# First group's loads among the stores, and more row scores in two rounds of an attention layer

## The chip, the cores and the metric

The kernel runs on one core of a Trainium2 chip. Its engines are TensorE (PE in the rows, with its weight loads as PEld), VectorE (DVE), ScalarE (ACT), GpSimd (POOL) and SyncE (SP); a DMA that SP or ACT issues stands as SPq or ACTq. The metric is the device time of one execution in microseconds (us). Lower is better.

## The reference, cut to what matters

The input `x` is [4, 1024, 128] in f32. An attention layer with 16 heads of 8 columns is followed by a mixture of 8 experts; each adds its input back.

```python
y = layernorm(layernorm(x), w, b)                  # over the last axis
q, k, v = y @ wq, y @ wk, y @ wv                   # 16 heads of 8 columns
scores = q @ k.T / sqrt(8) + causal                # [4, 16, 1024, 1024], -inf above the diagonal
attn = softmax(scores) @ v
x = x + layernorm(x) + attn @ wo
x = x + layernorm(x) + mixture_of_experts(layernorm(x))
```

The change touches the projections and the attention; the mixture (from about 640 us on) is not touched.

## The kernel before, in words

**prepare** makes q, k and v. Its work comes in 8 halves `e` of 512 tokens, two for each of the four batches `b`. For each half PE transposes and multiplies, ACT copies the products out of PSUM (`copies(e)`, L503 to L517), and VectorE (`split_q`) and GpSimd (`split_k`) split each of q and k into three bf16 parts, so that bf16 matmuls give f32 accuracy. SP stores a half to DRAM with three DMAs (`store(e)`, L314 to L322): the parts of q, the parts of k, and the values. The buffers of the halves are three slots, `e % 3`, and `copies(e)` waits until the store of half `e - 3` has landed (semaphores `s_st[n]`, 48 more for every store). So the last copies, of half 7, wait for store 4.

**The loads of a group.** Attention works on 16 groups of 4 heads, four groups per batch. `load_group(eng, b, g)` (L140 to L151) brings one in with seven DMAs: for each of three parts one of q (QS, broadcast three times) and one of k (KS), 192 KB each, with an outer dimension of 3 and rows of 8 KB; then the values (VS, 236 KB in short rows). Group 0 is loaded by ACT at the end of prepare (L536 to L539), after its last copies: it waits for the constants (`s_init`) and for stores 0 and 1, which hold batch 0. Groups 1 and 2 are loaded by SP as the first thing in the attention's block, each later group `i + 3` at the start of group `i`. A block of code on all engines ends before the next begins.

**attention** needs for each group two kinds of score matmuls. Row scores (`row_piece`, L692) have tokens on the rows; VectorE takes each row's maximum from them (`maxima`, L819 and L823). Column scores (`col`, L735) are the same scores turned, with the negated maximum added inside the matmul; ACT takes their exponential (`exps`, L781), and PE multiplies by the values (`values`, L749). The maxima reach the matmul by a detour: GpSimd splits them, PE turns them (`turn`, L697), ACT copies them (`mrow`, L791), and SP writes them into QS with three small DMAs (`load_maxima`, L609), which stand in SP's order behind the loads of groups 1 and 2.

Each group has 12 rounds `k` (NR = 12), one for each block of 128 keys in each half of 512 queries; in round k PE does the value products of k and the column scores of round k + 2 (AHEAD = 2), head by head. Rounds 3 and 11 end a half of the queries: there ACT first copies the output out of PSUM (`evac`, L785), and then does its exps. ACT's exps free one of three column buffers (COLS = 3); the fourth column score of a round waits for the round's first exp.

Row scores run ahead by up to a group and three quarters. They go through four buffers (ROWS = 4), a ring: row score n waits until entry n - 4 is done. Beside row scores the ring holds `turn` and `out` (the output, turned by PE at L703 for VectorE to scale). A part of the ring, 85 entries, runs before the first round of group 0 (with the first column scores laid in from entry 70 on); this stretch is paced by VectorE.

**What sets the order.** `attention_plan` (L63 to L104) writes the ring out by hand. Each slot (round k, head h) has a cost: the columns of the column scores plus a share of the value products, (2, 1, 0, 1) by head. Row scores are dealt into the slots so that the columns done keep in step with the cost spent. A group has 48 row scores, 12 to a head, each of 128 to 512 columns, 18432 columns in all.

Of the kernel before, what the change touches and what calls it, by code (L numbers as in the profile page):

```python
# [13 lines left out]
PARTS = 3  # L14
# [4 lines left out]
AHEAD = 2  # L19
LEAD = 3  # L20
SHARES = (2, 1, 0, 1)
BEFORE_TURN = 12
ROWS = 4
COLS = 3
BUFS = 4
SLOTS = 3


def attention_rounds(S):
# [33 lines left out]
def attention_plan(rounds, units, groups, HG):  # L63

    NR, NU = len(rounds), len(units)
    lead = LEAD * NU // HG

    def rows(j, u0, u1):
        return [("row", j, u) for u in range(u0, u1)] if j < groups else []

    ring = rows(0, 0, NU) + rows(1, 0, BEFORE_TURN) + [("turn", 0)] + rows(1, BEFORE_TURN, lead)
    slots = {None: range(len(ring))}
    ends = [max(k for k, r in enumerate(rounds) if r[0] == qh) for qh in range(2)]
    cost = []
    for k in range(NR):
        for h in range(HG):
            pv = rounds[(k + 1) % NR if h == HG - 1 else k][3]
            cost.append(rounds[(k + AHEAD) % NR][3] + pv * SHARES[h])
    whole, total = sum(cost), sum(unit_width(u) for u in units)
    for i in range(groups):  # L80
        work = rows(i + 1, lead, NU) + rows(i + 2, 0, BEFORE_TURN)
        work += [("turn", i + 1)] * (i + 1 < groups) + rows(i + 2, BEFORE_TURN, lead)
        spent, done, at = 0, 0, 0
        for k in range(NR):
            for h in range(HG):
                begin = len(ring)
                if i > 0 and (k, h) == (1, 2):
                    ring.append(("out", i - 1, 1))
                if (k, h) == (ends[0] + 2, 2):
                    ring.append(("out", i, 0))  # L90
                spent += cost[HG * k + h]
                while at < len(work):
                    need = unit_width(units[work[at][2]]) if work[at][0] == "row" else 0
                    if (done + need / 2) * whole > spent * total:
                        break
                    ring.append(work[at])
                    done += need
                    at += 1
                if (k, h) == (NR - 1, HG - 1):
                    ring += work[at:]  # L100
                slots[i, k, h] = range(begin, len(ring))
    slots["end"] = range(len(ring), len(ring) + 1)
    ring.append(("out", groups - 1, 1))
    return ring, slots  # L104


def build(nc, x, ln_w, ln_b, wq, wk, wv, wo, rw, rb, w1, b1, w2, b2, sw1, sb1, sw2, sb2, out):


    B, S, D = x.shape  # L110
    H, _, HD = wq.shape
    HG = 4
# [7 lines left out]
    VW = HD + 1  # L120
    VWIN = (HG - 1) * VW + 32
    VALL = (H - HG) * VW + VWIN
    ROW = 2 * D + 1
    STORES = 3
# [5 lines left out]
    rounds = attention_rounds(S)  # L130
    units = row_units(T, HG)
    ring, slots = attention_plan(rounds, units, B * G, HG)
    NR, NU = len(rounds), len(units)
    diag = [r for r, (qh, kt, q0, n) in enumerate(rounds) if kt * P == q0]

    qd = nc.dram_tensor("q_parts", [B, PARTS, P, S], BF16).ap()
    kd = nc.dram_tensor("k_parts", [B, PARTS, P, S], BF16).ap()
    vd = nc.dram_tensor("v_columns", [B, P, T, VALL], F32).ap()

    def load_group(sp, b, g):  # L140

        own = slice(g * HG * HD, (g + 1) * HG * HD)
        for i in range(PARTS):

            at = slice(i * PARTS * HD, (i + 1) * PARTS * HD)
            q_i = qd[b, i, own, :].rearrange("(e h) t -> e (h t)", h=HG)
            sp.dma_start(QS[at, g].rearrange("p h t -> p (h t)"),
                         q_i.unsqueeze(0).broadcast_to([PARTS, HD, HG * S])).then_inc(s_ld[g], 16)
            sp.dma_start(KS[at, g].rearrange("p h t -> p (h t)"),
                         kd[b, :, own, :].rearrange("j (e h) t -> j e (h t)", h=HG)).then_inc(s_ld[g], 16)  # L150
        sp.dma_start(VS[:, g], vd[b, :, :, g * HG * VW:g * HG * VW + VWIN]).then_inc(s_ld[g], 16)  # L151

    with ExitStack() as ctx:
        def sb(name, shape, dt=F32):
# [20 lines left out]
        QS = sb_attention("QS", [P, G, HG, S], BF16)  # L175
# [21 lines left out]
                pool.memset(empty[:, 2 * D:].bitcast(U32), N).then_inc(s_empty, 1)  # L197

        common = dict(locals())
        prepare(nc, sem, load_group, common)  # L200
        attention(nc, sem, load_group, common)
        attention_bufs.close()
        with ExitStack() as late:
# [42 lines left out]
    eng.sem_inc(passed, 1)  # L246


def prepare(nc, sem, load_group, L):

    (x, ln_w, ln_b, wq, wk, wv, tokens, own_scale, own_offset, ident, psum, qd, kd, vd, KS, causal, s_init, s_st) = (
        L[n] for n in "x ln_w ln_b wq wk wv tokens own_scale own_offset ident psum qd kd vd KS causal s_init s_st".split())
# [14 lines left out]
    with ExitStack() as ctx:  # L267
# [40 lines left out]
        with nc.Block() as block:  # L308
            @block.sync
            def _(sp):  # L310
# [3 lines left out]
                def store(e):  # L314
                    b, u = divmod(e, 2)
                    n = e % SLOTS
                    for a, dst in ((0, qd), (1, kd)):
                        sp.wait_ge(s_parts[a], e + 1)
                        sp.dma_start(dst[b, :, :, u * W:(u + 1) * W].rearrange("i p t -> p i t"),
                                     parts[:, n, a]).then_inc(s_st[n], 16)  # L320
                    sp.wait_ge(s_vw, e + 1)
                    sp.dma_start(vd[b, :, u * CH:(u + 1) * CH, :], vwin[:, n]).then_inc(s_st[n], 16)  # L322
# [6 lines left out]
                    load_tokens(b)  # L329
                for e in range(HALVES):  # L330
                    store(e)

            @block.gpsimd
            def _(pool):
# [144 lines left out]
            def _(act):  # L479
# [53 lines left out]
                        normalise(b + 1)  # L533
                    copies(2 * b + 1)

                act.wait_ge(s_init, 3)  # L536
                for u in range(2):
                    act.wait_ge(s_st[u], 16 * STORES)
                load_group(act, 0, 0)  # L539


def attention(nc, sem, load, L):
# [886 lines left out]
```

## Time and profile before

| what | us |
|---|---|
| median of 3 runs | 808.95 |
| lowest, highest | 799.28, 814.84 |
| profiled execution, its own time | 805.85 |
| its span in the profile | 804.1 |
| PE busy in the span | 679.8 |
| VectorE busy | 524.4 |
| ScalarE busy | 451.4 |
| first row score of the attention starts | 87.94 |
| last output copied by ScalarE starts | 613.90 |

Times of rows are from the span's start. A row of the timeline has start, duration, engine, line and operation, and in brackets how long the engine was idle before it and what ended that. Matmul ends are modelled, so the distance of two starts says more about PE's pace than a duration.

### The profile page before, as it was taken

To read this page: it belongs to the slowest core of one execution; us is meant where nothing else is said; L and a number is where in the kernel's file an instruction comes from. 1 tells how busy PE (TensorE), PEld (TensorE's weight loads), DVE (VectorE), ACT (ScalarE), POOL (GpSimd) and SP (SyncE) were. 2 spreads that over 40 slices of the span, in tenths; PEclk is the share of its full clock that TensorE was granted. 3 is DMA by queue.
4 is the path that set the end of the run, shared out by engine and by line. 5 is a ranking of instruction groups with operands and counts; after the bars stand their busy time and mean duration, and the time that the engine had idled before them with its cause. 6 is when DMAs were issued, how large, how long until landed. Compare 5 with 4: busy or idle time off the path is not lost. (4 is left out here: it accounts for less than half of the span.)

```text
span 804.1 us, 13301 instructions
## 1 busy us (share of the span) xinstructions
PE 679.8 (85%) x4212; PEld 307.4 (38%) x4212; DVE 524.4 (65%) x1733; ACT 451.4 (56%) x1009; POOL 220.9 (27%) x337
## 2 busy tenths in 40 slices
PE   3570589999999999999999999999787799959983
PEld 2340123333333333333333333333124667745763
DVE  5841597688888888888888888888101857211322
ACT  3770004576776776776776776677674553324340
POOL 4662001122222222222122123123112002751444
PEclk9885555799999999999999999999977869998997
DMA  6454211010210210210210110100522401444430
GB/s 115 168 189 156 97 54 42 33 48 31 69 54 27 67 54 25 68 55 29 65 57 29 61 59 28 59 2 3 163 54 57 105 1 47 144 137 129 137 106 23
DMA packets 67219, 57.23 MB, mean 71 GB/s; under 512 B 33681, under 2 KB 61074, under 8 KB 64848
## 3 DMA queue, kind: packets, MB, share of 16 engines
q1 hardware_dynamic: 57150, 46.73, 19.3%
q0 software_dynamic: 2560, 6.03, 2.0%
q10 hardware_dynamic: 7442, 3.66, 1.8%
q8 instruction: 32, 0.52, 0.3%
q14 instruction: 35, 0.29, 0.1%
HBM read 34.65 MB, written 21.64 MB: 70 GB/s over the span
## 5 line engine op out<-in xcount | busy, mean ns | idle before, releaser
L781 ACT ACTIVATE probs<-psum 128x512 f32<-128x512 f32 (+3 forms) x768 | 327.7, 503 | 150.6 <-PE psum L735 147.2
L692 PE MATMUL psum<-KS,QS 72*128 72x512 bf16 (+3 forms) x768 | 241.1, 352 | 38.3 <-DMA VS<-v_columns 28.9
L819 DVE CUSTOM_DVE_ANT_0 psum<-psum,causal 128x128 f32<-128x128 f32 (+3 forms) x512 | 245.6, 504 | 35.1 <-PE psum L692 34.7
L735 PE MATMUL psum<-QS,KS 75*128 75x512 bf16 (+3 forms) x768 | 243.5, 341 | 18.4 <-ACT probs L781 17.0
L823 DVE TENSOR_REDUCE cand<-psum 128x1 f32<-128x512 f32 x256 | 175.8, 687 | 52.1 <-PE psum L692 51.0
L749 PE MATMUL psum<-probs,VS 128*32 128x512 f32 (+3 forms) x1536 | 170.9, 518 | 0.6 <-POOL probs L655 0.6
L655 POOL TENSOR_SCALAR_AFFINE_SELECT probs<-probs 128x512 f32<-128x512 f32 x128 | 81.2, 634 | 319.7 <-ACT probs L781 319.7
L735 PEld LDWEIGHTS psum<-QS,KS 75*128 75x128 bf16 x768 | 73.9, 99 | 220.0 <-ACT probs L781 165.1
L692 PEld LDWEIGHTS psum<-KS,QS 72*128 72x128 bf16 x768 | 76.0, 100 | 100.0 <-issue 31.2
L819 DVE DVE_READ_ACCUMULATOR2_ANT cand<- 128x1 f32 x512 | 72.5, 142 | 0.0
L749 PEld LDWEIGHTS psum<-probs,VS 128*32 128x32 f32 x1536 | 30.8, 110 | 52.3 <-issue 45.2
L1159 POOL DMA_INDIRECT sorted_rows<-rowbuf,slot x32 | 31.5, 985 | 68.3 <-DVE slot L1382 58.8
L1394 DVE TENSOR_TENSOR res<-xs,psum 128x128 f32<-128x128 f32 x32 | 9.2, 288 | 56.0 <-PE psum L1237 56.0
L1169 POOL DMA_INDIRECT out_dram<-res,xs x32 | 31.6, 986 | 46.4 <-DVE res L1396 39.1
L836 DVE RECIPROCAL rden<-psum 128x16 f32<-128x16 f32 x32 | 8.1, 253 | 49.3 <-PE psum L703 49.3
L791 ACT ACTIVATE mrow<-psum 96x128 bf16<-96x128 bf16 x16 | 4.2, 265 | 59.5 <-PE psum L697 59.5
L640 POOL CAST negm<-negmax 128x32 bf16<-128x32 f32 x16 | 3.4, 209 | 102.3 <-DVE negmax L828 102.3
L1237 PEld LDWEIGHTS psum<-w_s,hid 128*128 128x128 f32 x256 | 29.7, 192 | 3.3 <-issue 3.3
L1181 PE MATMUL psum<-xnT,sw_s 128*128 (+1 forms) x64 | 29.7, 618 | 0.9 <-ACTq L1260 0.9
L1181 PE MATMUL psum<-xsT,w_s 128*128 128x512 f32 x64 | 30.5, 620 | 0.0
L1188 PEld LDWEIGHTS psum<-sw_s,hid 128*128 128x128 f32 x256 | 29.2, 192 | 1.5 <-issue 1.4
L1237 PE MATMUL psum<-w_s,hid 128*128 128x128 f32 x256 | 29.7, 275 | 0.0
(160 smaller groups left out, 555.0 us busy)
## 6 DMA issues: line engine op xcount, KB each, us to landing
QS<-q_parts SPq DMA_DIRECT2D x45, 192.0 KB
KS<-k_parts SPq DMA_DIRECT2D x45, 192.0 KB
sorted_rows<-empty SPq DMA_DIRECT2D x1, 4112.0 KB, 16.8
w_s<-in_L_ffn_w_dram SPq DMA_DIRECT2D x16, 256.0 KB, 3.7
VS<-v_columns SPq DMA_DIRECT2D x15, 236.0 KB
q_parts<-parts SPq DMA_DIRECT2D x8, 384.0 KB, 2.6
k_parts<-parts SPq DMA_DIRECT2D x8, 384.0 KB, 3.0
v_columns<-vwin SPq DMA_DIRECT2D x8, 334.0 KB, 3.5
```

The lines of the kernel that those rows point to most:

```text
L655: pool.affine_select(out=tri, in_=tri, compare_op=ALU.is_ge, fill=0.0, base=0, pattern=[[0, HG], [1, P]], channel_multiplier=-1).then_inc( ...
L692: pe.matmul(psum[:, buf, 0:n], QS[0:STACK, g, h, qt * P:(qt + 1) * P], KS[0:STACK, g, h, c * 512:c * 512 + n], start=True, stop=True).then ...
L735: pe.matmul(cols[c % COLS][:, 0:n], KS[0:STACK + PARTS, g, h, kt * P:(kt + 1) * P], QS[0:STACK + PARTS, g, h, q0:q0 + n], start=True, stop ...
L749: last = pe.matmul(outs[32 * h:32 * h + 32, q0 - qh * HQ:HQ], VS[:, g, kt, h * VW:h * VW + 32], probs[:, R % 4, h, 0:n], start=(kt == 0), ...
L781: act.activation(probs[:, R % 4, h, 0:n], cols[(R * HG + h) % COLS][:, 0:n], ACT.Exp).then_inc(s_exp, 1)
L819: dve.tensor_tensor_reduce(tile, tile, causal[:, 512 - n:], 1.0, MASKED, ALU.add, ALU.max, cand[:, j % 2, qt, h, 0:1]).then_inc(s_max, 1)
L823: dve.reduce_max(cand[:, j % 2, qt, h, 1:2], tile, AX.X).then_inc(s_max, 1)
L1159: pool.indirect_dma_start(out=sorted_rows, out_offset=bass.IndirectOffsetOnAxis(ap=slot[:, t:t + 1], axis=0), in_=rowbuf[:].rearrange("p b ...
L1169: pool.indirect_dma_start(out=out.rearrange("b s d -> (b s) d"), out_offset=bass.IndirectOffsetOnAxis(ap=xs[:, v, t, 2 * D:].bitcast(U32), ...
L1181: pe.matmul(psum[:, c], w[:, c * P:(c + 1) * P], x, start=True, stop=True).then_inc(s_h, 1)
L1188: last = pe.matmul(psum[:, 4 + u, t * P:(t + 1) * P], hid[:, u, c, t * P:(t + 1) * P], w[:, c], start=(c == 0), stop=(c == FC - 1))
L1237: last = pe.matmul(psum[:, 4 + q % 2, 0:P], hid[:, u, c, t * P:(t + 1) * P], w2_s[:, v, c], start=(c == 0), stop=(c == FC - 1))
```

## The change

It does two things. The first group's loads move from ACT, after its last copies, to SP: part 0 behind store 3, part 1 behind store 4, part 2 behind store 5, the values behind store 6. `load_group` is split in two helpers for that; the other groups' loads are as before. And the planner counts 300 columns more for each of the four slots of rounds 3 and 11 (`ends`), in which ACT copies an output, so that more row scores are dealt there and fewer elsewhere.

```diff
+COPY_OUT = 300
+FIRST_LOAD = 3
...
             pv = rounds[(k + 1) % NR if h == HG - 1 else k][3]
-            cost.append(rounds[(k + AHEAD) % NR][3] + pv * SHARES[h])
+            cost.append(rounds[(k + AHEAD) % NR][3] + pv * SHARES[h] + (COPY_OUT if k in ends else 0))
...
+    def load_part(sp, b, g, i):
+        own = slice(g * HG * HD, (g + 1) * HG * HD)
+        at = slice(i * PARTS * HD, (i + 1) * PARTS * HD)
+        q_i = qd[b, i, own, :].rearrange("(e h) t -> e (h t)", h=HG)
+        sp.dma_start(QS[at, g].rearrange("p h t -> p (h t)"),
+                     q_i.unsqueeze(0).broadcast_to([PARTS, HD, HG * S])).then_inc(s_ld[g], 16)
+        sp.dma_start(KS[at, g].rearrange("p h t -> p (h t)"),
+                     kd[b, :, own, :].rearrange("j (e h) t -> j e (h t)", h=HG)).then_inc(s_ld[g], 16)
+    def load_values(sp, b, g):
+        sp.dma_start(VS[:, g], vd[b, :, :, g * HG * VW:g * HG * VW + VWIN]).then_inc(s_ld[g], 16)
...
                 for e in range(HALVES):
                     store(e)
+                    if e == FIRST_LOAD:
+                        sp.wait_ge(s_init, 3)
+                        for u in range(2):
+                            sp.wait_ge(s_st[u], 16 * STORES)
+                    if FIRST_LOAD <= e < FIRST_LOAD + PARTS:
+                        load_part(sp, 0, 0, e - FIRST_LOAD)
+                    if e == FIRST_LOAD + PARTS:
+                        load_values(sp, 0, 0)
...
-                act.wait_ge(s_init, 3)
-                for u in range(2):
-                    act.wait_ge(s_st[u], 16 * STORES)
-                load_group(act, 0, 0)
```

## Rows read from the trace of the kernel before

**Rows 1.** The page's 40 equal slices of the span, 20.1 us each, in tenths.
```profile
PE   3570589999999999999999999999787799959983
DVE  5841597688888888888888888888101857211322
PEclk9885555799999999999999999999977869998997
```
**Rows 2.** Waits of 50 to 120 us: total, times, longest.
```profile
PE psum L692 <- DMA VS<-v_columns: 28.9, 1, 28.9
```
**Rows 3.** Timeline, 43 to 122 us: DMA issues and what starts behind them.
```profile
43.52 0.48 SPq L322 DMA_DIRECT2D v_columns<-vwin  x1
...
45.47 0.36 SPq L319 DMA_DIRECT2D q_parts<-parts  x1
...
57.39 0.60 ACT L513 ACTIVATE full<-psum 128x512 f32<-128x512 f32 x1 [0.20 <-DVE parts L421]
...
59.14 1.32 ACTq L147 DMA_DIRECT2D QS<-q_parts  x1
...
64.10 0.61 ACTq L151 DMA_DIRECT2D VS<-v_columns  x1
...
67.01 2.36 SPq L147 DMA_DIRECT2D QS<-q_parts  x1
...
70.17 6.72 SPq L147 DMA_DIRECT2D QS<-q_parts  x1
...
87.94 1.23 PE L692 MATMUL psum<-KS,QS 72*128 72x512 bf16 x4 [28.92 <-DMA VS<-v_columns]
...
117.28 1.87 SPq L609 DMA_DIRECT2D QS<-mrow  x3
...
121.06 0.63 PE L735 MATMUL psum<-QS,KS 75*128 75x512 bf16 x1
```
**Rows 4.** Windows: length, PE, PEld, DVE, ACT, POOL busy, clock, DMA share, GB/s.
```profile
74.00:76.00 2.00, 0.00 (x0) 0.00 (x0) 0.00 (x0) 0.00 (x0) 0.00 (x0) 0.50 0.19 80
...
112.00:114.00 2.00, 1.63 (x5) 0.49 (x5) 2.00 (x10) 0.00 (x0) 0.66 (x3) 0.50 0.19 70
...
116.00:118.00 2.00, 1.58 (x5) 0.36 (x3) 2.00 (x9) 1.06 (x2) 0.00 (x0) 0.50 0.00 0
```
**Rows 5.** ACT's DMA queue from 84 to 90 us: packets, MB, share.
```profile
q10 hardware_dynamic: 35, 0.01, 0.6%
```
**Rows 6.** DMA issues of 57 to 62 us, store 6's values: KB, us to landing.
```profile
v_columns<-vwin SPq DMA_DIRECT2D x1, 334.0 KB, 15.2
```
**Rows 7.** ACT's timeline: the output copies in round 11 of two groups.
```profile
315.42 0.63 ACT L785 ACTIVATE osum<-psum 128x512 f32<-128x512 f32 x1
...
345.12 0.63 ACT L785 ACTIVATE osum<-psum 128x512 f32<-128x512 f32 x1
```
**Rows 8.** PE's timeline: round 11, and the end of round 5.
```profile
315.39 0.38 PE L692 MATMUL psum<-KS,QS 72*128 72x512 bf16 x1
315.61 0.34 PE L735 MATMUL psum<-QS,KS 75*128 75x384 bf16 x1
316.49 0.34 PE L735 MATMUL psum<-QS,KS 75*128 75x384 bf16 x1 [0.54 <-ACT probs L781]
...
331.82 0.26 PE L697 MATMUL psum<-identb,negm 128*96 128x128 bf16 x1
332.47 0.39 PE L692 MATMUL psum<-KS,QS 72*128 72x512 bf16 x1 [0.39 <-DVE cand L819]
332.79 1.07 PE L749 MATMUL psum<-probs,VS 128*32 128x512 f32 x8
```
**Rows 9.** One window of 30 us in the attention, columns as in rows 4.
```profile
315.12:345.12 30.00, 28.70 (x205) 10.49 (x203) 26.03 (x87) 21.55 (x52) 7.19 (x14) 1.00 0.16 50
```
**Rows 10.** The same stretch of a group, in group 0 and group 1, as windows.
```profile
121.00:153.00 32.00, 31.95 (x124) 10.02 (x122) 21.25 (x69) 16.33 (x33) 4.66 (x10) 0.54 0.14 45
164.00:183.00 19.00, 17.96 (x126) 6.75 (x124) 15.84 (x51) 15.00 (x34) 4.75 (x11) 1.00 0.19 59
```

More of the change, by code:

```diff
@@ L138, in build @@
     vd = nc.dram_tensor("v_columns", [B, P, T, VALL], F32).ap()
+    def load_part(sp, b, g, i):
[8 more added lines that the diff above has]
+        sp.dma_start(VS[:, g], vd[b, :, :, g * HG * VW:g * HG * VW + VWIN]).then_inc(s_ld[g], 16)
     def load_group(sp, b, g):
-        own = slice(g * HG * HD, (g + 1) * HG * HD)
         for i in range(PARTS):
[L145 to L151, printed above, removed]
+            load_part(sp, b, g, i)
+        load_values(sp, b, g)
     with ExitStack() as ctx:
@@ L199, in build @@
         common = dict(locals())
-        prepare(nc, sem, load_group, common)
+        prepare(nc, sem, load_part, load_values, common)
         attention(nc, sem, load_group, common)
@@ L246, in wait_apart, with prepare @@
     eng.sem_inc(passed, 1)
-def prepare(nc, sem, load_group, L):
+def prepare(nc, sem, load_part, load_values, L):
     (x, ln_w, ln_b, wq, wk, wv, tokens, own_scale, own_offset, ident, psum, qd, kd, vd, KS, causal, s_init, s_st) = (
```

## The prediction

> **What bounds the kernel now.** I read the page's slices first. TensorE (PE) is at 9 tenths or more from about 90 to 600 us, yet its granted clock is 5 tenths from about 60 to 140 us, and slice 4 (60 to 80 us) is empty for PE [rows 1]. The waits of the stretch 50 to 120 us name the hole: PE's first row-score matmul of the attention waited 28.9 us for the first group's values [rows 2]. The timeline of that stretch says why [rows 3]: ScalarE (ACT) issues the seven loads of group 0 only from 59.14 to 64.71, after its last copy; SyncE (SP) starts on group 1 at 67.01, behind its last store, so the new block opens there; PE starts at 87.94.
>
> The windows show what the loads run on [rows 4]: with nothing but QS and KS loads in flight the DMA share is 0.19, which is 3 engines of 16, at 80 GB/s. So one 192 KB load takes 196.6 KB / 80 GB/s = 2.5 us on three engines, six take 15 us, and I add 2 us for the values: 17 us per group. All of them meet on the same three engines, because two queues together stay at 0.19. Group 0's last packets shared them with group 1's: between 84 and 90 us ACT's queue (q10) still moved 35 packets, only 0.01 MB [rows 5]. The stores suffered as well: store 6's values took 15.2 us to land [rows 6].
>
> In the attention I read one group's period from ScalarE's timeline, 315.42 to 345.12, 29.7 us [rows 7], and then PE's waits in it [rows 8]. PE is the bound, 28.70 busy of 30.00, VectorE (DVE) is second with 26.03 [rows 9]. The few PE waits are the whole prize of the second edit.
>
> **Edit 1, the first group's loads.** Removed: seven issues on ACT, which nobody on ACT misses. Added to SP: after stores 3, 4 and 5 two issues each, after store 6 one. Seven issues took 5.57 us [rows 3], 0.8 each, so 1.6 us for a pair; the gap before store 4 is 45.47 - 44.00 = 1.5 us, so the issues push SP's later stores by nothing much. The three new waits of SP (constants and stores 0 and 1, all due long before 44 us) cost about nothing; queued behind them on SP is only store 4, which SP would not issue before 45.47.
>
> The cost is on the three engines. A store puts (384 + 384 + 334) KB on 16 engines, 70 KB each, 2.7 us at 26.5 GB/s. I take it that SP's queue is served in the order of issue, which is the worst case for what stands behind a load. From about 46 us the three engines then have: part 0 (5 us), store 4, part 1, store 5, part 2, store 6, the values (2 us): 3 x 5 + 3 x 2.7 + 2 = 25 us, so they land near 71, with 1.5 us of completion 72.5. Store 4 lands near 55.5; ACT's last copies need it at 57.39 [rows 3], so 2 us of margin hides the delay; if that cover were gone, each us more would move the block by one. A second limit is SP's own issue: with a backlog of stores and loads one issue took 6.72 us [rows 3]. Here q, k and v of store 7 are issued into such a backlog, so the block opens at perhaps 70 instead of 67. I take PE's start as 72.5, where both meet: 15.4 us earlier. Ends: 20.9 us (PE starts when the block opens today) and 6 us (two issues of 6.7 us in a row move the opening to 80).
>
> What is late next: the three engines again. They have group 1 and 2 to load, 34 us, after store 7 ends near 73.5, so until about 107.5. Today they end near 114, as the share falls to 0 after it [rows 4]. That is a gain of 7 us, not of 15. Behind them on SP's queue goes the load of the row maxima, three small DMAs that today are issued from 117.28 to 119.15 and that the first column score (PE L735, 121.06) needs. After the change they would be issued from 101.9, and are stuck behind group 2 on the three engines until about 107.5. So PE stalls about 2 us there, and its first column score comes near 108, not 105.7. Edit 1 gives 121 - 108 = 13 us. Its ends stay 20.9 and 6.
>
> A rule speaks against this placing. Rows 5 show that with loads and stores in two queues the engines took turns between them. The Trainium skill, page DMA: Bandwidth & Descriptors, section Queues, rings and completion order, says that each DMA engine round-robins between its queue rows but consumes one ring in order. By that rule a store behind a pair of loads on SP's ring waits for all 5 us of it, where it now takes turns; the trace agrees with the taking of turns and has no store behind a load to show the rest. The sum would be the same by it, for the order above already assumes it; were the stores served in turns, store 4 would land near 53 and the sum would be 0 to 2 us better. What it would do if ACT did wait is rival 2.
>
> **Edit 2, the plan.** Rounds 3 and 11 of 12 weigh 1200 more columns, so the planner's due points shift. Following the code, row columns per round 0 to 11 are today 1280, 1280, 1152, 1536, 2176, 2304, 2048, 1664, 1536, 896, 1280, 1280, and after 1280, 768, 1664, 2048, 1664, 1792, 2048, 1664, 1536, 640, 1536, 1792. The sum, 18432, is the same, so no PE or DVE work goes. What can go are waits.
> - Rounds 10 and 11: ACT does four exps of 512, the copy of 0.47 us, then the next exp, and PE's fourth column score waits for it. PE streams 512 columns in 0.22 us [rows 8], but from 315.61 to 316.49 did 0.88 us for a 384-column score (0.16): 0.7 us empty. ACT's chain fixes the length of the two rounds, so the 768 columns put in them (0.32 us) are free and leave another place.
> - Round 5: today the turned maxima go to PE at 331.82, then a row score waits for its buffer 0.39 us, and the value products start at 332.79 [rows 8]. After, that row comes behind the value products (1 us), by when DVE has freed the buffer. Saved: 0.97 less 0.13 for the turn less the row's own 0.21 and the gap before values of 0.1: 0.5 us.
> - Round 3 gets the row that round 4 loses, behind ACT's wait, so nothing is hidden there; rounds 1 and 2 swap a row. 0 us.
> - Round 4's buffer gap (0.1) goes, and round 6 may get one of up to 0.25 where three rows stand together. 0 us.
> Sum 0.8 us a group; I take 0.7, since DVE has only 4 us to spare. Full groups at full clock are 13, so 9 us. Bounds: PE's whole idle time is 1.30 us of 30 [rows 9], so at most 13 x 1.3 = 17 us; and if the denser rounds 2 and 3 (3712 columns instead of 2688) bring two DVE waits like the 0.39 one, a loss of 0.8 a group, 10 us.
>
> **Sum.** Profiled execution: span 804.1, own time 805.85. 805.85 - 13 - 9 = 784 us. The median of the runs is 808.95, 3 us above the profiled one, and they spread over 15.6 us; I forecast **785**.
>
> **Rivals.**
> 1. Only edit 1 pays: the planner's move trades ACT waits for DVE waits, or its rounding moves rows so that nothing gets hidden. For it: DVE is 87% busy and PE's waits are small; against it: the 0.39 and 0.54 us waits are real and stand just where rows move. Time 806 - 13 = 793.
> 2. Edit 1 is mostly swallowed by SP's ring: stores pile up behind loads, an issue blocks as at 70.17, the block opens near 80, and the maxima queue behind group 2. For it: rows 3 show the blocking; against it: the loads are spread with 5 to 6 us between pairs. Gain 6, with edit 2: 791; were ACT's last copies held too, 796.
> 3. Edit 1 pays more: the maxima's small DMAs slip through and PE starts at 70: gain 17, with edit 2 780.
> 4. Slower than before: PE's clock. It is at half from before the block opens until about 150 us, though PE is then busy: the same stretch of a group, first exp to maxima, took 32 us at a mean clock of 0.54 and 19 us at 1.00 [rows 10]. So a us at half clock costs 0.4 us. What lets it rise at 150 no row shows, and the change rearranges just these rounds. If the rise came 55 us of attention later than it would, that takes the 22 us back; if 110 us later, the time is 827. For it: the clock stayed low through 30 us of a full PE; against it: the first group goes through the same matmuls in nearly the same order. Price at 80 us later: +32, 816.
>
> **How the numbers follow.** Forecast case, both edits pay (777 to 791): 0.57. Rival 1: 0.15. Rival 2: 0.13. Rival 3: 0.08. Rival 4: 0.07, half of it beyond 2%. A change of 2%, 16 us, is about what a measurement of this kernel tells from none, so faster means under about 791. All of rival 3, nearly all of the forecast case and some of rival 2 lie there: faster 0.66, same 0.30, slower 0.04. The range, 773 to 801, takes rivals 1 to 3 and leaves out the extreme ends (805.85 - 20.9 - 17 = 768, and 805.85 - 6 + 10 = 810) and rival 4.
>
> **What would show it.** Right: PE's first row score at 70 to 75 us, not 88, and SP's issues of store 7 long or late; the share 0.19 until about 107; PE's first column score about 2 us later behind its neighbours than now, near 108, with VectorE idle just before; the period of a group 29.0 instead of 29.7; no DVE wait after the turned maxima; PE's wait for ACT at round 11 shorter by 0.2 to 0.3 us, the one at round 3 unchanged. Wrong: a start after 80 us, ACT waiting for a store before its last copies, a period of 29.7 or more with new waits on DVE in rounds 2 and 3, or a clock that stays at 0.50 well past 140 us.

## The result and the profile after

The changed kernel took 771.95 us in the median of 4 runs (763.52 to 780.31), the kernel before 807.27 in 4 runs beside it; the ratio is 0.9495, 95% interval 0.9401 to 0.9589. Ratios leave out slow runs, those more than 1.5% above the fastest run of the same kernel; medians keep them. I had forecast 785 with a range of 773 to 801: right in direction, too small, and just outside the range. The four runs lie in two pairs, near 763.6 and near 780.2, and the profiled execution (span 778.6) belongs to the upper pair; a second profile of the same code (experiment 3, span 763.1) shows the lower one, and sizes below come from both.

The timeline of the changed kernel from 62 to 110 us, which answers to [rows 3]:

```profile
62.28 1.71 SPq L154 DMA_DIRECT2D VS<-v_columns  x1
64.03 5.62 SPq L328 DMA_DIRECT2D q_parts<-parts  x1
69.70 0.91 SPq L328 DMA_DIRECT2D k_parts<-parts  x1
70.65 0.97 SPq L331 DMA_DIRECT2D v_columns<-vwin  x1
72.03 0.73 SPq L147 DMA_DIRECT2D QS<-q_parts  x1
...
73.58 1.22 PE L706 MATMUL psum<-KS,QS 72*128 72x512 bf16 x4 [13.51 <-DMA VS<-v_columns]
...
102.92 2.57 SPq L623 DMA_DIRECT2D QS<-mrow  x3
...
109.38 0.61 PE L749 MATMUL psum<-QS,KS 75*128 75x512 bf16 x1 [2.48 <-DMA QS<-mrow]
```

The reader is to see three things. SP's issue of store 7 blocks for 5.62 us behind the values, so the block opens at 72.0 instead of 67.0. PE's first row score starts at 73.58 instead of 87.94. And the first column score has a new wait, 2.48 us for the maxima (QS<-mrow), whose three small DMAs SP issued from 102.92 to 105.49; the score came 3.9 us behind the last of them, where in the kernel before it came 1.9 us behind (119.15 to 121.06). The windows say what stood in front of them; columns as in [rows 4]:

```profile
68.00:70.00 2.00, 0.00 (x0) 0.00 (x0) 0.00 (x0) 0.00 (x0) 0.00 (x0) 0.50 0.19 72
...
102.00:104.00 2.00, 1.46 (x4) 0.50 (x5) 2.00 (x8) 1.43 (x2) 0.00 (x0) 0.50 0.19 78
106.00:108.00 2.00, 0.90 (x2) 0.18 (x2) 2.00 (x8) 0.00 (x0) 0.00 (x0) 0.50 0.21 65
108.00:110.00 2.00, 0.62 (x2) 0.28 (x3) 0.42 (x2) 0.00 (x0) 0.00 (x0) 0.50 0.04 9
```

The share of about 0.19, three engines of 16, lasts until 108 us, and PE's row scores dry up while VectorE drains what it has.

In the groups, ScalarE's output copies of round 11, against [rows 7], and PE's round 11, the end of round 3 and the end of round 5, against [rows 8]:

```profile
180.37 0.62 ACT L799 ACTIVATE osum<-psum 128x512 f32<-128x512 f32 x1
...
208.90 0.62 ACT L799 ACTIVATE osum<-psum 128x512 f32<-128x512 f32 x1
```

```profile
180.66 0.33 PE L749 MATMUL psum<-QS,KS 75*128 75x384 bf16 x1
180.83 0.38 PE L706 MATMUL psum<-KS,QS 72*128 72x512 bf16 x1
181.43 0.34 PE L749 MATMUL psum<-QS,KS 75*128 75x384 bf16 x1 [0.23 <-ACT probs L795]
...
190.01 0.39 PE L749 MATMUL psum<-QS,KS 75*128 75x512 bf16 x1
190.23 0.44 PE L706 MATMUL psum<-KS,QS 72*128 72x128 bf16 x2
190.60 1.07 PE L763 MATMUL psum<-probs,VS 128*32 128x512 f32 x8
...
196.41 0.26 PE L711 MATMUL psum<-identb,negm 128*96 128x128 bf16 x1
196.60 1.06 PE L763 MATMUL psum<-probs,VS 128*32 128x512 f32 x8
```

The period is 28.53 us. In round 11 a 512-column row score now stands in the hole and the modelled wait fell from 0.54 to 0.23. The wait for VectorE behind the turned maxima (0.39) is gone: the value products start 0.19 us after the turn, not 0.97. And at the end of round 3, where the kernel before waited 0.33 us for ScalarE (its rows stand with experiments 5 to 7), the fourth column score (190.01) has no wait any more. A window of 29 us, against [rows 9]: PE is busy all but 0.40 us, where it had 1.30 us idle in 30.

```profile
179.00:208.00 29.00, 28.60 (x205) 10.77 (x203) 26.08 (x87) 21.82 (x54) 7.20 (x14) 1.00 0.16 51
```

Stage by stage, from the same two views (first starts on PE, output copies on ScalarE). "Group 0" is from the first column score to the group's round-11 copy, "13 groups" from there to the same copy of group 13, "last two" from there to the last copy, and "rest" from there to the end of the span. The last five columns add up to the span.

| kernel | span | first row score | first column score | group 0 | 13 groups | last two | rest |
|---|---|---|---|---|---|---|---|
| before | 804.1 | 87.9 | 121.1 | 44.9 | 388.2 | 59.7 | 190.2 |
| before, second profile | 801.4 | 92.0 | 125.2 | 36.4 | 388.2 | 62.1 | 189.5 |
| changed | 778.6 | 73.6 | 109.4 | 42.5 | 370.9 | 65.3 | 190.5 |
| changed, second profile | 763.1 | 72.3 | 108.2 | 37.8 | 370.9 | 56.2 | 189.9 |
| loads only | 782.6 | 72.9 | 108.8 | 37.0 | 386.2 | 62.7 | 188.0 |
| plan only | 793.7 | 98.3 | 131.4 | 37.7 | 372.9 | 61.3 | 190.4 |

The 13 groups are the same to 0.1 us in both profiles of a kernel. All that differs between profiles of the same code stands in the other stages.

### The profile page after: what moved, and what is told of

Same layout as the page of the kernel before. It is cut to its first block and busy times, and to the rows that moved or that the text cites. A ratio compares the mean times of both kernels' runs of the same rounds, so it can differ in the third digit from the quotient of the medians.

```text
span 778.6 us, 13301 instructions
## 1 busy us (share of the span) xinstructions
PE 684.7 (88%) x4212; PEld 315.0 (40%) x4212; DVE 521.2 (67%) x1733; ACT 453.2 (58%) x1009; POOL 220.6 (28%) x337
## 5 line engine op out<-in xcount | busy, mean ns | idle before, releaser
L706 PE MATMUL psum<-KS,QS 72*128 72x512 bf16 (+3 forms) x768 | 234.5, 352 | 17.6 <-DMA VS<-v_columns 13.5
L763 PE MATMUL psum<-probs,VS 128*32 128x512 f32 (+3 forms) x1536 | 174.2, 527 | 0.6 <-POOL probs L669 0.6
L833 DVE DVE_READ_ACCUMULATOR2_ANT cand<- 128x1 f32 x512 | 72.5, 142 | 0.0
L1251 PEld LDWEIGHTS psum<-w_s,hid 128*128 128x128 f32 x256 | 29.7, 192 | 3.3 <-issue 3.3
L1251 PE MATMUL psum<-w_s,hid 128*128 128x128 f32 x256 | 29.7, 275 | 0.0
L1202 PE MATMUL psum<-sw_s,hid 128*128 128x128 f32 x256 | 29.4, 275 | 0.0
```

The lines of the kernel that those rows point to most:

```text
L706: pe.matmul(psum[:, buf, 0:n], QS[0:STACK, g, h, qt * P:(qt + 1) * P], KS[0:STACK, g, h, c * 512:c * 512 + n], start=True, stop=True).then ...
L763: last = pe.matmul(outs[32 * h:32 * h + 32, q0 - qh * HQ:HQ], VS[:, g, kt, h * VW:h * VW + 32], probs[:, R % 4, h, 0:n], start=(kt == 0), ...
L833: dve.tensor_tensor_reduce(tile, tile, causal[:, 512 - n:], 1.0, MASKED, ALU.add, ALU.max, cand[:, j % 2, qt, h, 0:1]).then_inc(s_max, 1)
L1202: last = pe.matmul(psum[:, 4 + u, t * P:(t + 1) * P], hid[:, u, c, t * P:(t + 1) * P], w[:, c], start=(c == 0), stop=(c == FC - 1))
L1251: last = pe.matmul(psum[:, 4 + q % 2, 0:P], hid[:, u, c, t * P:(t + 1) * P], w2_s[:, v, c], start=(c == 0), stop=(c == FC - 1))
```

## The experiments

Fifteen more runs were made, three of them repeats of a kernel, each timed beside the kernel before. A first warning on what a ratio can tell: the kernel before, run under another name against itself (experiment 9), gave 1.0085, interval 1.0046 to 1.0124. So one per cent between two sets of runs is nothing, and below that I read profiles, not ratios.

**Each edit alone, the whole again, and the maxima's place (1 to 4).**

```diff
-COPY_OUT = 300
+COPY_OUT = 0
```

> The changed kernel with the planner's extra weight set to 0, so only the loads have moved. Theory: the two edits add up. PE's first row score comes at 73.6 us and its first column score at 109.4 us, as in the changed kernel (87.9 and 121.1 before), so this kernel is 11.7 us faster than before, about 795 us. The period of a group stays at 29.7 to 30.0 us. Rival: the planner's edit is worth little by itself and the clock of the first rounds makes the difference; then this kernel takes nearly the whole gain, about 775 us.

Measured: 784.86 us median, ratio 0.9656 (0.9576 to 0.9736), more gain than the theory said (795) and half way to the rival's 775. The first row score came at 72.91 and the first column score at 108.79, as expected. But group 0 took 37.0 us, at a mean clock of 0.85, where the profile before had 44.9 at 0.67 (1.00 is 2.4 GHz, 0.50 is 1.2 GHz, and what lies between is a mean of the two); and the period was 29.70 throughout, where before it alternates between 29.7 and 30.0 [rows 7 show a short one], 2 us in 13 groups. So my 11.7 us of the loads' edit was measured against one profile's start and clock.

The rows say where the alternation stands. In the kernel before, ScalarE's first exp of round 2 comes 6.75 us behind the output copy at 315.42 and 7.04 us behind the one at 345.12:

```profile
322.17 2.06 ACT L781 ACTIVATE probs<-psum 128x512 f32<-128x512 f32 x4 [0.89 <-PE psum L735]
352.16 2.06 ACT L781 ACTIVATE probs<-psum 128x512 f32<-128x512 f32 x4 [1.17 <-PE psum L735]
```

PE's column score just ahead starts 6.27 us behind the copy both times (321.69 and 351.39), so ScalarE itself starts 0.28 us later, which is the difference of the two periods. It does so in every second group of all four profiled kernels whose group 0 is loaded by ScalarE, and in none of the thirteen others. Why it does is not shown.

Experiment 2 was the kernel before plus the `COPY_OUT` term in the cost, with ACT still loading group 0.

> The kernel before with the planner's edit alone; the loads stay on ACT. Theory: PE starts at 88 us as before, the period of a group falls from 29.85 to 28.53 us, 13 times, so 17 us, and the first group gains about 1 us more: 18 us faster than before, about 789 us. By the size that I predicted (0.7 us a group) it would be 9 us faster, about 798 us. Rival (clock): the whole of what was not predicted comes from the time at half clock, then the gain of this kernel differs from run to run and has no fixed part above 9 us.

Measured: 786.47 us, ratio 0.9705 (0.9645 to 0.9764). 13 groups took 372.9 us, 15.3 less than before, with the alternation still there (28.8 and 28.5). So the gain has a fixed part above 9 us, and the rival falls. The surprise is PE's start, 98.3 us, in a kernel whose code up to there is the one before.

> The changed kernel, unchanged, for a second profile. Its runs lay near 764 and near 780 us; the profiled one at 778.6 us of span was at half clock from 534.8 to 568.9 us, in the last two groups, which took 5.6 us more than before. Theory: the two levels of its time differ by the clock alone, in the last two groups and in the first rounds; a profile of the lower level has a period of 28.53 us all the same and less time at half clock. Rival: the groups' period itself differs between the levels.

Measured: ratio 0.9484 (0.9398 to 0.9570). The theory holds: 370.9 us for the 13 groups in both profiles; group 0 took 4.7 us less and the last two groups 9.1 less than in the first. The last two groups as windows, first the changed kernel, then the same code again:

```profile
522.76:588.09 65.33, 57.88 (x316) 15.71 (x314) 11.28 (x39) 40.06 (x98) 13.27 (x23) 0.74 0.27 67
```

```profile
516.90:573.10 56.20, 47.03 (x316) 13.87 (x314) 11.28 (x39) 39.78 (x98) 13.27 (x23) 0.94 0.29 78
```

The same 316 matmuls, a mean clock of 0.74 against 0.94, and 9 us.

By the ratios the edits do not add up: 3.4 and 3.0% alone, 5.2% together. By the profiles their parts in the 13 groups do: 2.0 us (388.2 to 386.2) and 15.3 us (388.2 to 372.9) alone, 17.3 together. What is missing in the ratios stands in the stages that differ between runs of the same code, and no run splits it further.

```diff
-                for j in range(1, 3):
-                    load(sp, *divmod(j, G))
+                load(sp, *divmod(1, G))
                 ...
                 load_maxima(0)
+                load(sp, *divmod(2, G))
```

> The changed kernel, with the loads of group 2 put behind the first load of the row maxima on SP. Theory: the maxima's three small DMAs stood behind group 2's loads on three engines; without them they land 1.9 us after their issue, near 105.5 us, the wait of 2.5 us for QS<-mrow goes, the first column score comes near 107 us, and the kernel is 2 to 3 us faster than the changed one. Rival: the maxima wait for something else, and the first column score stays at 109.4 us; or group 2, now loaded from 105 to 123 us, comes too late for its first row score in round 3 of group 0 (near 127 us) and the gain is lost there.

Measured: ratio 0.9442 (0.9358 to 0.9525), not to be told from the changed kernel. The profile tells both halves. The first column score came at 106.69, 33.1 us behind the first row score as in the kernel before, and the wait for QS<-mrow is gone; so group 2's loads were what the maxima stood behind. And the rival's second half came true as well: group 2 came late for its first row score.

```profile
125.75 0.58 PE L706 MATMUL psum<-KS,QS 72*128 72x512 bf16 x1 [2.24 <-DMA VS<-v_columns]
```

The 2.5 us were given back as 2.2, 19 us later. The bound was the three engines, not the order.

**Which rounds pay (5 to 7).** The ring's order is the same in the old and the new deal; only the borders between slots move, and the columns dealt are equal at the ends of rounds 0, 2, 4 and 11. So the new borders can be taken for some rounds alone:

```diff
+    ring, slots = plan_with(rounds, units, groups, HG, 0)
+    new_ring, new_slots = plan_with(rounds, units, groups, HG, COPY_OUT)
+    for at, span in new_slots.items():
+        if isinstance(at, tuple) and at[1] in NEW_ROUNDS:
+            slots[at] = span
```

> Loads as in the changed kernel; of the planner's new deal only rounds 1 and 2 (one 512-column row score moves from round 1 to round 2; the order in the ring is the same). Theory: ScalarE's chain of exps, output copy and exp fixes the time from round 2's first column score to round 3's fourth, just as it does in rounds 10 and 11, so a row score put into round 2 is hidden: the period falls by 0.2 us or a little more, 3 to 5 us over 13 groups. As predicted (a mere swap): 0 us, period 29.7 to 30.0.

> Loads as in the changed kernel; of the planner's new deal only rounds 3 and 4 (one 512-column row score moves from the head of round 4 to the end of round 3, behind ScalarE's wait). Both theories: nothing is hidden, only the buffer gap of 0.1 us in round 4 goes: period 0.1 us shorter, 1 to 2 us in all.

> Loads as in the changed kernel; of the planner's new deal only rounds 5 to 11 (the row score behind the turned maxima goes to round 6, and 768 columns into rounds 10 and 11). Theory and prediction agree: round 5 shorter by 0.8 us, round 6 longer by 0.1, the period 0.8 to 0.9 us shorter, 11 to 12 us over 13 groups. Rival: the rounds' gains only come together with rounds 1 to 4, and the period falls by much less.

Measured: 779.88, 779.71 and 775.89 us, ratios 0.9650, 0.9623 and 0.9597 with intervals that overlap each other and that of the loads alone (0.9656). The times can't tell these kernels apart; the periods can. Output copies of round 11 of two groups in the three kernels (rounds 1 and 2, then 3 and 4, then 5 to 11):

```profile
204.61 0.63 ACT L812 ACTIVATE osum<-psum 128x512 f32<-128x512 f32 x1
...
234.10 0.63 ACT L812 ACTIVATE osum<-psum 128x512 f32<-128x512 f32 x1
```

```profile
204.94 0.63 ACT L812 ACTIVATE osum<-psum 128x512 f32<-128x512 f32 x1
...
234.50 0.63 ACT L812 ACTIVATE osum<-psum 128x512 f32<-128x512 f32 x1
```

```profile
210.27 0.62 ACT L812 ACTIVATE osum<-psum 128x512 f32<-128x512 f32 x1
...
239.15 0.62 ACT L812 ACTIVATE osum<-psum 128x512 f32<-128x512 f32 x1
```

| rounds dealt anew | period | gain on 29.70 | predicted |
|---|---|---|---|
| 1 and 2 | 29.49 | 0.21 | 0 |
| 3 and 4 | 29.57 | 0.13 | 0 |
| 5 to 11 | 28.88 | 0.82 | 0.8, taken as 0.7 |
| all | 28.53 | 1.17 | 0.7 |

The three gains add up to the whole, so the rounds act apart. The distances of ScalarE's first exps say which round changes, against the loads alone. Rounds 1 and 2 dealt anew: round 1 is 0.22 us shorter and round 2 no longer. Rounds 3 and 4: round 3 is 0.22 us longer and round 4 0.35 us shorter. Rounds 5 to 11: round 5 is 0.78 us shorter, round 6 0.13 longer, round 9 0.11 shorter, and rounds 10 and 11 take their 768 columns without growing. The rounds 1 and 2 are a mere swap, and still pay 0.21 us, the length of one 512-column score: the theory of the second chain stands. PE's timeline shows it directly. In the kernel before, ScalarE's first exp of round 2 starts at 322.17 and PE's fourth column score of round 3 at 325.27, 3.10 us apart; in the changed kernel they start at 186.91 and 190.01, 3.10 again, though a row score more lies between. The same length in rounds 10 and 11 is 313.49 to 316.49 and 178.44 to 181.43, 3.00 and 2.99. Between these two points ScalarE's chain (four exps, the copy, one exp) sets the time and PE's row scores are free. The kernel before, at the end of round 3:

```profile
324.34 0.38 PE L735 MATMUL psum<-QS,KS 75*128 75x512 bf16 x1
324.56 0.38 PE L692 MATMUL psum<-KS,QS 72*128 72x512 bf16 x1
325.27 0.39 PE L735 MATMUL psum<-QS,KS 75*128 75x512 bf16 x1 [0.33 <-ACT probs L781]
```

**The loads and the engines that carry them (8 to 10).**

```diff
-        sp.dma_start(QS[at, g]..., q_i.unsqueeze(0).broadcast_to([PARTS, HD, HG * S]))
-        sp.dma_start(KS[at, g]..., kd[b, :, own, :].rearrange("j (e h) t -> j e (h t)", h=HG))
+        for j in range(PARTS):
+            rows = slice((i * PARTS + j) * HD, (i * PARTS + j + 1) * HD)
+            sp.dma_start(QS[rows, g]..., q_i)
+            sp.dma_start(KS[rows, g]..., kd[b, j, own, :].rearrange("(e h) t -> e (h t)", h=HG))
```

> The changed kernel with each QS and KS load cut in three DMAs of 8 rows, so that the outer dimension is 8 instead of 3. Theory: a load's outer dimension sets how many DMA engines carry it; the DMA share with only such loads in flight rises from 0.19 to 0.5, a group's loads take 6 to 7 us instead of 17, group 0 has landed when the block opens, and the wait for the maxima goes. SP issues 18 DMAs of 0.7 us instead of 6 a group, which delays the stores between which they stand by up to 3 us a part, so the block opens near 72 us as now or some us later; first column score at 105 to 109 us, total 0 to 4 us faster than the changed kernel. Rival: the stores of halves 4 to 7 are held up by SP's issues, ACT's last copies wait, and the block opens after 76 us: slower than the changed kernel.

Measured: 756.12 us median, ratio 0.9338 (0.9261 to 0.9415); again in experiment 15, 759.19 us and 0.9468 (0.9373 to 0.9563). The first row score came at 69.15 us, the first column score at 102.27, with no wait for the maxima; that is 3 to 4 and 6 to 7 us earlier than in the two profiles of the changed kernel. SP's issue of store 7 took 1.94 us, not 5.62, and the block opened at 67.7 us. The traffic of groups 1 and 2 ended near 90 us instead of 108, the share falling to 0 in the second window:

```profile
88.00:90.00 2.00, 1.89 (x5) 0.52 (x5) 2.00 (x10) 0.00 (x0) 0.00 (x0) 0.50 0.12 24
90.00:92.00 2.00, 1.87 (x5) 0.41 (x4) 2.00 (x8) 0.00 (x0) 0.00 (x0) 0.50 0.00 0
```

My fear for SP was wrong: an issue of 8 rows took 0.29 us, not 0.7, so 18 cost 5.2 us a group against 4.1 for the six.

```profile
70.78 0.29 SPq L150 DMA_DIRECT2D KS<-k_parts  x1
71.12 0.29 SPq L149 DMA_DIRECT2D QS<-q_parts  x1
```

> The kernel before, unchanged, for a second profile. With the plan alone and the loads still on ACT's queue, PE started at 98.3 us and not at 87.9. Theory: where group 0's last packets share three engines packet by packet with group 1's, PE's start differs from run to run, between 88 and 98 us, and the profile from which I predicted was an early one; here the start comes late or early, and the clock rises 15 to 30 us after the first column score. Rival: the start at 98.3 us belongs to the plan's edit and this kernel starts at 88 us again.

Measured: PE's first row score at 92.04 us, after a wait of 32.0. With [rows 3] and experiment 2 that makes 87.9, 92.0 and 98.3 us for the same code, while nine profiles of kernels with the loads on SP's queue and three engines start between 72.3 and 73.6. The clock part of the expectation missed: it rose 10 us after the first column score here, not 15 to 30. ACT's queue while group 0's tail crawls, 82 to 88 us, answers to [rows 5]: 87 packets and 0.02 MB in 6 us.

```profile
q10 hardware_dynamic: 87, 0.02, 1.6%
```

```diff
+                sp.wait_ge(s_ld[0], 16 * NLD)
                 for j in range(1, 3):
                     load(sp, *divmod(j, G))
```

> The kernel before with one wait more: SP loads groups 1 and 2 only when group 0 has landed, so ACT's queue has the three engines for itself. Theory: group 0 lands 17 to 18 us after 60.3, near 78 us, and PE starts there, 10 to 20 us earlier than before; group 1 lands at 95 to 97, before its first row score at 103; group 2 and the maxima behind it land near 113, so the first column score comes near 114 us, not 121 or later: 7 us or more faster than before. Rival: the three engines are the bound whatever the order; then the start stays at 88 us or later, or what it gains is lost at the first column score.

Measured: PE's first row score at 82.78, first column score at 119.0 after a wait of 2.9 us for the maxima. The timeline has SP's first load behind the new wait and its maxima behind the backlog:

```profile
82.66 0.90 SPq L147 DMA_DIRECT2D QS<-q_parts  x1
...
112.11 2.99 SPq L609 DMA_DIRECT2D QS<-mrow  x3
```

With nothing of group 1 or 2 beside it group 0 landed 5 to 16 us earlier than in the three profiles of the order before, so taking turns did cost that. It landed 5 us later than I said, since the last stores still shared the engines, and the first column score was 2 to 12 us earlier. The time, 800.46 us and ratio 0.9923 (0.9886 to 0.9959), is no further from 1 than what the kernel before shows against itself. To wait is a poor half of the edit: with the loads among the stores the first column score comes 10 us earlier still (108.2 to 109.4).

**The clock (11 to 15).**

```diff
                 for n in slots[None]:
                     fill(n)
+                    if n < len(slots[None]) - 2 * early:
+                        pe.matmul(outs[:, 0:P], ident[:], ident[:], start=True, stop=True, skip_group_check=True)
```

> The changed kernel with a 128-column f32 matmul of the identity behind each of the 69 ring entries ahead of the first column score; its result goes to the output bank, which the first value product overwrites (work added, none left out). Theory: the clock is low in the first rounds because PE's work there, bf16 row scores paced by VectorE, did not lift it; the f32 matmuls lifted it in prepare within a few us. Then the clock rises near 80 us, the stretch from the first column score to the end of group 0 takes 33 us instead of 37 to 42, and the time is 4 to 9 us lower and differs less between runs. Rival: the clock is not a matter of what PE does in that stretch, and stays at half until after 119 us; then the added matmuls cost up to 0.25 us an entry, 10 us or more.

> The same added matmuls in the kernel whose loads run on eight engines (756 us). Theory: PE starts at 69 us as there, the clock rises within 10 us, and group 0 takes 33 instead of 35 to 42 us: 2 to 8 us faster than that kernel, 750 to 754 us. Rival as in the run with the matmuls alone: slower by up to 10 us.

Measured: 768.54 us (0.9514, 0.9429 to 0.9598) and 767.0 us (0.9495, 0.9432 to 0.9559). The first is no faster than the changed kernel. The second is slower than the eight-engine kernel's 756 and 759, as its rival said; its first column score came at 106.71 us, 35.4 us behind the first row score where it was 33.1 without the added matmuls. The windows of the first show half the theory right and the useful half wrong:

```profile
80.00:109.00 29.00, 28.20 (x185) 22.59 (x183) 28.71 (x99) 1.56 (x2) 1.12 (x5) 0.99 0.23 82
114.00:134.00 20.00, 19.89 (x81) 5.85 (x81) 12.19 (x39) 9.28 (x21) 4.33 (x10) 0.51 0.19 63
134.00:151.00 17.00, 16.95 (x117) 6.40 (x116) 14.57 (x48) 12.10 (x29) 2.54 (x4) 0.97 0.04 13
```

The added f32 matmuls did lift the clock at 80 us, to 0.99, in the stretch that VectorE paces and where nobody needs it. It fell again at 114 us, with the rounds begun, and stayed low for 20 us with PE busy 19.89 of 20. So a full clock ahead of the rounds does not stay full within them, and my theory fell. Experiment 4, which adds no work, shows the same turn inside the rounds, with the clock at 1.00, then at 0.50 again, and PE busy over nine tenths of both windows:

```profile
118.00:124.00 6.00, 5.51 (x46) 1.99 (x43) 5.07 (x18) 4.80 (x13) 2.27 (x3) 1.00 0.20 75
125.00:135.00 10.00, 9.25 (x32) 2.27 (x33) 4.29 (x13) 3.12 (x6) 1.12 (x5) 0.50 0.29 93
```

Experiments 13 and 14 add such a matmul at two heads a round in the last two groups:

```diff
+                            if (i, k) >= (GROUPS - 2, 4) and h % 2 == 0:
...
+                                pe.matmul(psum[:, ring.index(("turn", GROUPS - 1)) % ROWS, 0:P], ident[:], ident[:], ...)
```

> The changed kernel with a 128-column f32 matmul of the identity at two of four heads in every round from round 4 of group 14 on, where no row score is left; its result goes to a row-score buffer that nothing reads (work added, none left out). Theory: the clock falls in the last two groups because PE has less to do there without row scores; then these 0.2 us matmuls, for which PE has time beside the exps, keep it at full, the last two groups take 56 us in every run instead of 56 to 65, and the level near 780 us goes. Rival: the fall is not set by that work; the last two groups still take up to 65 us, or more by the added matmuls.

> The same added matmuls in the kernel whose loads run on eight engines. Theory: 753 to 756 us in every run, with none near 773. Rival: as before, runs near 773 stay, and all are 1 to 3 us slower by the added work.

> The kernel whose loads run on eight engines, unchanged, for a second profile on one chip with the two others. Theory: 753 to 758 us, the first row score at 69 to 70 us and the first column score 33.1 us behind it without a wait for the maxima. Rival: the lead of 13 us over the changed kernel was mostly clock, and it comes out at 760 or more.

Measured: 763.75 us (0.9538, 0.9395 to 0.9682), 759.72 (0.9485, 0.9390 to 0.9580) and 759.19. In the profiles the last two groups took 56.7, 59.6 and 61.5 us, the last one without the added work. But the changed kernel had 56.2 us without them too, and one of the four runs of 13 was 775.35, so the upper level is not gone; one profile each can't tell a cause from luck, and this stays open. Experiment 14 had no run near 773 (its highest is 767.74), but its other runs lie at 758 to 760 and not at 753 to 756. Experiment 15 lies between its theory (753 to 758) and its rival (760 or more): the first row score at 68.37 and the first column score 33.1 us behind it came as said, and the lead in time over the changed kernel is between 0.2 and 1.7% by the two ratios, so its size is uncertain. What experiments 8 and 15 do show is the price of the clock. They are the same code; group 0's stretch in each:

```profile
102.27:137.57 35.30, 35.12 (x215) 12.57 (x214) 31.25 (x105) 23.59 (x55) 7.21 (x14) 0.86 0.35 42
```

```profile
101.49:146.09 44.60, 44.54 (x215) 14.65 (x214) 32.23 (x105) 24.84 (x55) 7.20 (x14) 0.66 0.28 34
```

At 0.86 the engine spent 2 x 0.14 x 35.3 = 10 us at half clock, at 0.66 it spent 2 x 0.34 x 44.6 = 30 us, and 20 us more at half clock cost 9.3 us: about 0.46 us each.

## Why the prediction was too small

**The opening of the attention.** The chain of reasons held, each with its number, in the profile of the changed kernel: SP's issue blocked (5.62 us, said to move the opening from 67 to about 70; it came at 72.0), first row score 73.58 (said 72.5), three engines busy until 108 (107.5), the maxima stuck behind them (2.48 us; 2), first column score 109.38 (108). Experiments 4 and 8 show that the stall is the three engines': it goes when group 2 is put behind the maxima or when more engines carry the loads. The rule of the Trainium skill (page DMA: Bandwidth & Descriptors, section Queues, rings and completion order) that one ring works in order now has its rows. The q parts of store 4, issued behind part 0 of the loads, took 5.3 us to land, where they took 2.7 before; the view of DMA issues has first the kernel before, then the changed one:

```profile
q_parts<-parts SPq DMA_DIRECT2D x1, 384.0 KB, 2.7
q_parts<-parts SPq DMA_DIRECT2D x1, 384.0 KB, 5.3
```

Its values, issued at 49.58, took 6.7 us and landed at 56.3 (I had said 55.5), and ACT's last copies start at 58.44 without a wait for them. The maxima too waited for loads of their own queue. So the rule changed no more than I had summed. The 1.5 us of completion in my sum stand in no row; the start came 1.1 us later than the sum. Rival 2 failed, since the opening moved by 5 us, not 13.

Against the profile that I predicted from, this term was even a little too large: 11.7 us (121.1 to 109.4) for 13. What was wrong is its base. I took PE's start of 87.9 us for a property of the kernel. It was the early one of three, and between the second profiles of both kernels the first column score came 17.0 us earlier. I had the reason in hand, ACT's small packets taking turns with SP's 8 KB ones, but not that its length differs from run to run.

**The plan.** This is the step that failed, and in size, not in kind: "Round 3 gets the row that round 4 loses, behind ACT's wait, so nothing is hidden there; rounds 1 and 2 swap a row. 0 us." I had seen that ScalarE's chain fixes rounds 10 and 11 and did not apply the same to rounds 2 and 3, which have the same copy. The first half of the sentence held: with rounds 3 and 4 alone, round 3 grows by the whole 0.22 us of its new row. The second half failed: a row score in round 2 is as free as one in round 10, 0.21 us a group. One of my signs failed with it: I had said that the wait at round 3 stays unchanged, and its 0.33 us are gone. I had also set round 4's buffer gap against a new one in round 6; with rounds 3 and 4 alone it is worth 0.13 us. And I cut 0.8 to 0.7 for VectorE's sake, though rounds 5 to 11 give 0.82. Together 1.17 us a group for 0.7: 386.2 - 370.9 = 15.3 us over 13 groups, for 9.

**What I had at nothing.** The alternation of periods in the kernel before is worth 2.0 us in 13 groups. It is there in all four profiled kernels with group 0's loads on ACT and in none with them on SP, so it goes with the loads' edit. It stands at one exp of ScalarE, as shown above, but its cause stays open. And the last two groups differ by the clock, 56.2 to 65.3 us in two profiles of the changed kernel.

The sum, with the second profiles of both kernels: first column score -17.0, group 0 +1.4, 13 groups -17.3 (plan -15.3, alternation -2.0), last two groups -5.9, rest +0.4 and rounding: -38.3 of span. With the first profiles it is -11.7, -2.4, -17.3, +5.6, +0.3: -25.5. The terms of the edits are 17 for the plan and alternation in both, 12 to 17 for the opening. The rest is -4.1 us in one pair and +3.5 in the other. It goes mostly with the time at half clock, which no edit sets by anything shown here, so how much of it a pair of profiles has is luck. The medians are 35.3 us apart, and what that has beyond the edits' 29 to 34 us is of this kind.

**The rivals.** Rival 1 (the plan pays nothing) is out by experiment 2's 372.9 us. Rival 3 had the nearest time (780, still 8 us above the median), but neither of its conditions came: PE started at 73.6 and not at 70, and the maxima did wait. Rival 4 priced a us at half clock at 0.4 (0.46 measured) but looked only for the bad side: the half clock in group 0 lasted 9 to 31 us in the seventeen profiles, with no order that I can see, before and after the change alike. Its cause stays open. That a full clock ahead of the rounds does not keep it full is shown; whether added work in the last two groups can is not.

## What to carry to other kernels

Where an engine that is not the bound has a fixed chain (here exps, a copy, an exp), a stretch between the two points where the bound engine meets it can be free for that engine's other work, and not only the hole where the wait is shown, as long as a wait is left at its end to be filled (0.33 us here, and a row of 0.21). Look at how many DMA engines a load runs on before moving it: cutting an outer dimension of 3 into loads of 8 rows brought the first column score to between 101.5 and 104.0 us, where no order of the three-engine loads got it below 106.7. Before sizing an edit by a start time that a DMA sets, take a second profile of the kernel before.

## What the runs showed of the hardware

- With nothing but loads of outer dimension 3 in flight the DMA share was 0.19 (72 to 80 GB/s), on one queue or on two: from 84 to 90 us of the kernel before SP's queue had 18.4% and ACT's 0.6%. With loads of 8 rows, and the values between them, it was 0.50 or more from 68 to 86 us.
- Short packets on one queue beside 8 KB ones on the other moved at the pace of the long ones: 87 packets with 0.02 MB in 6 us, beside 105 packets with 0.47 MB. Waiting for such a tail took 28.9, 32.0 and 37.9 us in three profiles of the same code.
- SP's issue of a DMA blocked for long when loads stood in its queue: 6.72 us before, 5.62 and 10.18 in the changed kernel. An issue of 24 rows of 8 KB took 0.68 us, one of 8 rows 0.29.
- TensorE's granted clock, full for 13 groups, was at half in group 0 for 9 to 31 us in kernels with the same rounds, with PE busy nearly all of the time (44.51 of 44.94 us at a mean of 0.67 in the kernel before). With f32 matmuls of 128 rows added in the stretch ahead it was full there, and at half again from 114 us, within the rounds.
- A us of group 0 at half clock instead of full cost about 0.46 us (experiments 8 and 15).
